# VectorE folds its fields into four running totals; the sum over fields reads 20 scaled fields and the totals

### Which function is being tuned?

```python
def _L0_rec_ref(inputs, f0, f1, f2):            # inputs (1024, 39, 16)
    xk = x0 = inputs
    outs = []
    for W in [f0, f1, f2]:                      # (39*39,128), (128*39,128), (128*39,128)
        b, f, d = x0.shape
        g = xk.shape[1]
        z = jnp.einsum('bfd,bgd->bfgd', x0, xk).reshape(b, f * g, d)
        cur = jnp.einsum('bpd,pm->bmd', z, W)
        outs.append(cur)
        xk = cur
    return jnp.sum(jnp.concatenate(outs, axis=1), axis=-1)      # (b, 384)
e = jnp.stack([tbl_0[ids[:, 0]], ...], axis=1)
h = jnp.concatenate([_L0_rec_ref(e, f0, f1, f2), dense_ctx], axis=1)
h = jnp.maximum(h @ W_top1 + b_top1, 0.0)
h = jnp.maximum(h @ W_top2 + b_top2, 0.0)
y = h @ W_top3
```

### What does the change do?

VectorE takes units 1, 3, 5, 7 and 9 (19 fields), ScalarE takes units 0, 2, 4, 6 and 8 (20 fields). VectorE no longer writes each of its fields to a place of its own. It works field by field, one instruction of 128 columns each: the first four fields start four totals, and each later one is multiplied and added into one of these totals in turn. The totals lie behind ScalarE's 20 fields in `scaled`, which holds 12 pairs in place of 20; a tile `room`, which nothing uses, keeps the rest of the space. The sum over fields reads 24 places in place of 40. The two halves of the sum stand behind VectorE's first and third unit. A few other VectorE and ScalarE tasks are put at new steps of the slot, `hid2` lies in the other copy of `scaled`, and the clearing of the empty place goes.

```diff
--- before.py
+++ after.py
@@ -38,7 +38,7 @@
 
 UNITS = -(-FIELDS // 4)
 RING = 5
-VECTOR_UNITS = (2, 5, 8)
+VECTOR_UNITS = (1, 3, 5, 7, 9)
 SCALAR_UNITS = tuple(u for u in range(UNITS) if u not in VECTOR_UNITS)
 BY_VECTOR = CHUNKS
 SPLIT_EVERY = 2
@@ -57,23 +57,26 @@
 FIRST_LAYER_AT_FIRST = {1: {4: 0, 6: 1, 8: 2}, 2: {0: 3, 1: 4, 2: 5, 4: 6}}
 FIRST_LAYER_AT = ({4: 0, 7: 1}, {1: 2, 4: 3, 7: 4}, {1: 5, 3: 6}, {})
 HIGH_X1_AT = (2, 6)
-LOW_X1_AT = (2, 4)
-SUM_X1_AT = (3, 4)
+LOW_X1_AT = (2, 8)
+SUM_X1_AT = (3, 8)
 TURN_X0R_AT = {1: (0, 5), 2: (4, 5), 3: (8, 5), 0: (12, 5)}
 COPY_X0R_AT = {1: (0, 6), 2: (4, 6), 3: (8, 6), 0: (12, 6)}
 
 GRAM_AT = {i: ((i + 2) % SLOTS, 3) for i in range(SLOTS)} | {1: (4, 4), 2: (4, 8)}
-COPY_GRAM_AT = {i: ((i + 2) % SLOTS, 6) for i in range(SLOTS)} | {0: (4, 1), 1: (4, 6), 2: (4, 9)}
+COPY_GRAM_AT = {i: ((i + 2) % SLOTS, 6) for i in range(SLOTS)} | {0: (4, 2), 1: (4, 6), 2: (4, 8)}
 THIRD_LAYER_FROM = (1, 8)
-COPY_S3_AT = (3, 4)
+COPY_S3_AT = (3, 8)
 X2_RING = 4
 SPREAD_RING = 4
 
 
 
 
-PAIRS = (FIELDS + 1) // 2
-EMPTY_PLACE = FIELDS
+SCALED_FIELDS = tuple(f for u in SCALAR_UNITS for f in range(4 * u, min(4 * u + 4, FIELDS)))
+CHAINS = 4
+PAIRS = (len(SCALED_FIELDS) + CHAINS) // 2
+VECTOR_FIELDS = FIELDS - len(SCALED_FIELDS)
+SUM_BEHIND = {1: 0, 5: 1}
 
 
 def turn_x0r_at(g, first):
@@ -128,6 +131,7 @@
         x1h = sb("x1h", [128, 2, GROUP_COLS], F32R)
         x1l = sb("x1l", [128, 2, GROUP_COLS], F32R)
         scaled = sb("scaled", [128, 2, PAIRS, CROSS, 2])
+        sb("room", [128, 2, (FIELDS + 1) // 2 - PAIRS, CROSS, 2])
         x2 = sb("x2", [128, X2_RING, CROSS])
         spread = sb("spread", [128, SPREAD_RING, FIELDS + 1, SLOT_B])
         gram = sb("gram", [128, FIELDS + 1, TILE_B])
@@ -155,7 +159,7 @@
         Sl = (S0l, W1l[:, 0:3 * 512].rearrange("p (c n) -> p c n", c=3))
 
         hid1 = scaled[:, 0, 0:8, :, :].rearrange("p (k c) m j -> p k (c m j)", k=HID1 // 128)
-        hid2 = scaled[:, 0, 8:12, :, :].rearrange("p (k c) m j -> p k (c m j)", k=HID2 // 128)
+        hid2 = scaled[:, 1, 0:4, :, :].rearrange("p (k c) m j -> p k (c m j)", k=HID2 // 128)
         hid1h = W1h[:, 3 * 512:3 * 512 + 2048].rearrange("p (k n) -> p k n", k=HID1 // 128)
         hid1l = W1l[:, 3 * 512:3 * 512 + 2048].rearrange("p (k n) -> p k n", k=HID1 // 128)
         y = x2[:, 0, 0:TILES]
@@ -170,7 +174,7 @@
                   + [(dense3_raw[:, 1, :], dense3[:, 1, :], dense3[low_context, 1, :], low_context)])
 
         SPLIT_HIGH_AT = {11: (0, 1), 12: (2, 3), 13: (4, 5, 6), 14: (7, 8), 15: (9, 10)}
-        SPLIT_LOW_AT = ((12, 3), (12, 4), (13, 3), (13, 4), (14, 2), (14, 3), (14, 4), (15, 2))
+        SPLIT_LOW_AT = ((12, 6), (12, 8), (13, 6), (13, 8), (14, 4), (14, 6), (14, 8), (15, 4))
 
 
         w0_a = shifted[0:PAIR_ROWS, 0, 0:CHUNKS, 0:CROSS]
@@ -189,7 +193,7 @@
         w1_low = sem("w1_low")
         w0_summed = sem("w0_summed")
         ones_set = sem("ones_set")
-        empty_set = sem("empty_set")
+        field_added = sem("field_added")
         idx_in = sem("idx_in")
         idx_made = sem("idx_made")
         stored = sem("stored")
@@ -210,7 +214,6 @@
         x1_low = sem("x1_low")
         unit_made = sem("unit_made")
         scalar_scaled = sem("scalar_scaled")
-        vector_scaled = sem("vector_scaled")
         x2_summed = sem("x2_summed")
         spread_made = sem("spread_made")
         gram_made = sem("gram_made")
@@ -232,7 +235,6 @@
         y_out = sem("y_out")
 
         NS = len(SCALAR_UNITS)
-        NV = len(VECTOR_UNITS)
 
         def product_made(n, o):
             if isinstance(n, int) and n * CHUNKS + o < BY_VECTOR:
@@ -248,7 +250,7 @@
         def scaled_before(u, slot):
 
             if u in VECTOR_UNITS:
-                return vector_scaled, slot * NV + VECTOR_UNITS.index(u) + 1
+                return field_added, slot * VECTOR_FIELDS + min(4 * VECTOR_UNITS.index(u) + 4, VECTOR_FIELDS)
             return scalar_scaled, slot * NS + SCALAR_UNITS.index(u) + 1
 
         def tiles(eng, body):
@@ -422,7 +424,6 @@
                     pool.tensor_copy(high, whole).then_inc(tower_high, 1)
 
             pool.memset(x0r[:, :, :, FIELDS:FIELDS + 1], 1.0).then_inc(ones_set, 1)
-            pool.memset(scaled[:, :, EMPTY_PLACE // 2, :, EMPTY_PLACE % 2], 0.0).then_inc(empty_set, 1)
             pool.wait_ge(idx_in, 32)
             make_idx(0, 0)
             emb_free(0, 0)
@@ -492,7 +493,7 @@
                     act.wait_ge(ones_set, 1)
                 else:
 
-                    act.wait_ge(vector_scaled, (n - 1) * SLOTS_G * NV)
+                    act.wait_ge(field_added, (n - 1) * SLOTS_G * VECTOR_FIELDS)
                     act.wait_ge(spread_made, (n - 1) * SLOTS_G)
                 nc.scalar.activation(x0r[:, g % 2, :, 0:FIELDS],
                                      misc_ps[:, 0:SLOTS_G * FIELDS].rearrange("p (j f) -> p j f", f=FIELDS),
@@ -512,7 +513,7 @@
                 a, b = unit_fields(u)
                 act.wait_ge(unit_made, slot * UNITS + u + 1)
                 for f in range(a, b):
-                    pair, j2 = divmod(f, 2)
+                    pair, j2 = divmod(SCALED_FIELDS.index(f), 2)
                     last = nc.scalar.activation(scaled[:, i % 2, pair, :, j2],
                                                 ring[u % RING][:, (f - a) * CROSS:(f - a + 1) * CROSS],
                                                 ACT.Copy, scale=x0r[:, g % 2, j, f:f + 1])
@@ -653,21 +654,25 @@
 
                     dve.wait_ge(x2_summed, 2 * (slot - 1))
                 dve.wait_ge(unit_made, slot * UNITS + u + 1)
-                q = a // 2
-                nc.vector.tensor_tensor(scaled[:, i % 2, q:q + 2, :, :].rearrange("p q m j -> p q j m"),
-                                        ring[u % RING][:].rearrange("p (q j m) -> p q j m", q=2, j=2),
-                                        x0r[:, g % 2, j, a:b].rearrange("p (q j) -> p q j", j=2).unsqueeze(3)
-                                        .to_broadcast([128, 2, 2, CROSS]),
-                                        ALU.mult).then_inc(vector_scaled, 1)
+                for f in range(a, b):
+                    added = 4 * VECTOR_UNITS.index(u) + f - a
+                    pair, j2 = divmod(len(SCALED_FIELDS) + added % CHAINS, 2)
+                    total = scaled[:, i % 2, pair, :, j2]
+                    made = ring[u % RING][:, (f - a) * CROSS:(f - a + 1) * CROSS]
+                    if added < CHAINS:
+                        nc.vector.tensor_scalar(total, made, x0r[:, g % 2, j, f:f + 1], None, ALU.mult).then_inc(field_added, 1)
+                    else:
+                        if f == a:
+                            dve.wait_ge(field_added, slot * VECTOR_FIELDS + added)
+                        nc.vector.scalar_tensor_tensor(total, made, x0r[:, g % 2, j, f:f + 1], total,
+                                                       ALU.mult, ALU.add).then_inc(field_added, 1)
 
             def sum_x2(t, i, half):
 
                 slot = t * SLOTS + i
                 if half == 0:
-                    if isinstance(slot, int) and slot == 0:
-                        dve.wait_ge(empty_set, 1)
                     dve.wait_ge(scalar_scaled, (slot + 1) * NS)
-                    dve.wait_ge(vector_scaled, (slot + 1) * NV)
+                    dve.wait_ge(field_added, (slot + 1) * VECTOR_FIELDS)
                     if not isinstance(slot, int) or slot >= X2_RING:
                         dve.wait_ge(gram_made, slot - X2_RING + 1)
                 cols = slice(64 * half, 64 * half + 64)
@@ -700,11 +705,11 @@
                         dve.wait_ge(x0r_copied, t * GROUPS + g + 1)
                     before = not (first and i == 0)
                     tb, ib = (t, i - 1) if i else (t - 1, SLOTS - 1)
-                    for step in range(5):
-                        if step in (0, 2, 4):
+                    for step in range(2 * len(VECTOR_UNITS) - 1):
+                        if step % 2 == 0:
                             scale_unit(t, i, VECTOR_UNITS[step // 2])
-                        elif before:
-                            sum_x2(tb, ib, step // 2)
+                        elif before and step in SUM_BEHIND:
+                            sum_x2(tb, ib, SUM_BEHIND[step])
                         if (i, step) == COPY_S3_AT and not first:
                             copy_s3(t - 1)
                         if g + 1 < GROUPS or left:
```

### What does the profiler show before the change?

How to read it: one execution, slowest core, us unless ns; L and a number is a source line. 1 busy time by engine, 2 the same in 40 slices (tenths; PEclk the granted TensorE clock), 3 DMA queues, 4 the chain that set the end, 5 groups by cost and what they waited for, 6 DMA issues and landing times. The chain is left out here.

```text
span 1299.2 us, 21325 instructions
## 1 busy us (share of the span) xinstructions
PE 1271.1 (98%) x5748; PEld 995.5 (77%) x5748; DVE 1016.4 (78%) x769; ACT 1016.8 (78%) x3667; POOL 920.2 (71%) x962
## 2 busy tenths in 40 slices
PE   6899999999999999999999999999999999999998
PEld 6567778777787777877787777877778777877777
DVE  2578986789878887789867898788877898678991
ACT  1578886788878888788877888788887888678951
POOL 7688988788848887588866888488875888552200
PEclk9999999999999999999999999999999999999999
DMA  6515332223322222123220232312212222200100
GB/s 184 137 11 149 70 69 70 65 70 71 70 68 41 66 65 47 61 70 70 70 69 2 70 69 70 68 41 64 67 47 61 70 70 70 68 1 1 40 17 1
DMA packets 161932, 80.91 MB, mean 62 GB/s; under 512 B 139706, under 2 KB 146208, under 8 KB 161600
## 3 DMA queue, kind: packets, MB, share of 16 engines
q1 hardware_dynamic: 151460, 77.31, 22.9%
q0 software_dynamic: 10240, 2.58, 2.4%
q10 hardware_dynamic: 156, 0.24, 0.1%
HBM read 71.89 MB, written 8.20 MB: 62 GB/s over the span
## 5 line engine op out<-in xcount | busy, mean ns | idle before, releaser
L516 ACT ACTIVATE scaled<-ring,x0r 128x128 f32<-128x128 f32 x3456 | 961.9, 442 | 210.6 <-PE ring L811 202.1
L674 DVE TENSOR_REDUCE x<-scaled 128x64 f32<-128x2560 f32 x256 | 719.0, 2809 | 0.1
L807 PE MATMUL ring<-W1h,x1h 128*128 128x512 f32 (+1 forms) x1280 | 574.7, 449 | 6.5 <-DVE scaled L657 3.8
L811 PE MATMUL ring<-W1h,x1l 128*128 128x512 f32 (+1 forms) x1280 | 498.2, 389 | 0.0
L808 PE MATMUL ring<-W1l,x1h 128*128 128x512 f32 (+1 forms) x1280 | 497.5, 389 | 0.0
L657 DVE TENSOR_TENSOR scaled<-ring,x0r 128x512 f32<-128x512 f32 x384 | 263.9, 687 | 225.6 <-PE ring L811 219.8
L365 POOL DMA_INDIRECT emb<-in_tables,idx x320 | 310.1, 969 | 79.9 <-issue 74.2
L807 PEld LDWEIGHTS ring<-W1h,x1h 128*128 128x128 f32 x1280 | 240.9, 188 | 88.9 <-issue 21.4
L374 POOL TENSOR_TENSOR shifted<-shifted 117x512 f32<-117x512 f32 (+1 forms) x217 | 280.8, 1295 | 13.0 <-DMA shifted<-rows 11.6
L808 PEld LDWEIGHTS ring<-W1l,x1h 128*128 128x128 f32 x1280 | 241.8, 189 | 61.2 <-issue 20.7
L811 PEld LDWEIGHTS ring<-W1h,x1l 128*128 128x128 f32 x1280 | 240.7, 188 | 53.4 <-DVE x1l L637 0.4
(11 more groups left out here) (75 smaller groups left out, 448.5 us busy)
## 6 DMA issues: line engine op xcount, KB each, us to landing
shifted<-rows SPq DMA_DIRECT2D x64, 468.0 KB
shifted<-rows SPq DMA_DIRECT2D x32, 702.0 KB
shifted<-rows SPq DMA_DIRECT2D x93, 78.0 KB
rows<-emb SPq DMA_DIRECT2D x96, 72.0 KB
emb<-in_tables,idx POOLq DMA_INDIRECT x320
W<-in_w SPq DMA_DIRECT2D x2, 2496.0 KB, 13.0
WT_raw<-in_wt SPq DMA_DIRECT2D x1, 768.0 KB, 4.5
rows<-emb SPq DMA_DIRECT2D x32, 18.0 KB
```

The source lines that it names most:

```text
L516: last = nc.scalar.activation(scaled[:, i % 2, pair, :, j2], ring[u % RING][:, (f - a) * CROSS:(f - a + 1) * CROSS], ACT.Copy, scale=x0r[: ...
L674: nc.vector.tensor_reduce(x2[:, i % X2_RING, cols], scaled[:, i % 2, :, cols, :].rearrange("p q m j -> p m q j"), AX.XY, ALU.add).then_inc ...
L807: nc.tensor.matmul(dst, x1h[:, g % 2, c], W1h[:, w], start=True, stop=False)
L811: nc.tensor.matmul(dst, x1l[:, g % 2, c], W1h[:, w], start=False, stop=True).then_inc(unit_made, 1)
```

### How fast was the old version?

| | |
|---|---|
| median of 3 runs | 1303.5 us (1300.73 to 1304.8) |
| profiled execution's own time | 1301.06 us |
| its span in the trace | 1299.2 us |
| TensorE matmul busy | 1271.1 us, 98%, 5748 instructions |
| VectorE busy | 1016.4 us, 78%, 769 instructions |
| ScalarE busy | 1016.8 us, 78%, 3667 instructions |
| GpSimd busy | 920.2 us, 71%, 962 instructions |
| granted TensorE clock, mean | 0.998 |

### What was expected?

The prediction took TensorE to bound the kernel, its work unchanged, so only its waits could shrink: 1303.5 us less 3 us in the last tile and 2 us in the body gave 1298.5 us, range 1291 to 1315.

### Faster or slower?

Run time went up by 3.6%.

The changed kernel took 1349.88 us (1348.93 to 1351.65) against 1303.1 us: 1.0362 times as long, 95% interval 1.0341 to 1.0383. That is 46.8 us more, where 1298.5 us had been forecast and 1315 us was the end of the range.

The account below looks back on a forecast made before the run.

Parts of the forecast that it names:

- the price: VectorE's 19 single-field operations of 128 elements per slot: 0.20 us each, 3.9 us; with both sums 7.2 us, as before.
- the room: From 621.12 to 656.90 us TensorE was busy 35.72 of 35.78 us, while VectorE had 5.1 us to spare.
- The gain that was forecast: TensorE's waits shrink as units come free sooner: 3 us in the last tile, 2 us in the body.
- The half-sum's price: VectorE's sum over 12 pairs instead of 20, 1536 elements: 1.67 us each, 3.3 us for both in a slot.
- ScalarE was off the path: ScalarE, with 20 fields instead of 27 at 0.26 us each, saves 1.9 us per slot without setting the time.
- The way to the slower side that was named: Multiply-adds with a scalar from memory cost 0.30 us: VectorE 37.4 us per group, about 1343 us; chance of slower 0.20.

### Why was the prediction wrong?

The forecast was 1298.5 us, a gain of 5 us; the changed kernel took 1349.88 us, 46.8 us more than the kernel before.

**The main cause.** In the changed kernel VectorE multiplies and adds its 19 fields of a slot one by one. These single-field operations read their scalar (x0's column) from memory (SBUF) and cost 0.26 us each. With a constant in the instruction instead (x0's factor left out for these fields), and nothing else changed, they took 0.20 us each (281 ns long in place of 343) and the kernel took 1302.45 us, against 1302.65 us for the kernel before in the same series: the whole loss was gone. The Trainium skill's page "Vector Engine (DVE) Microarchitecture Reference", section "Measured stream behaviour on trn2", gives built-in operations 1.0417 ns per column and about 75 ns each. For 128 columns that makes an estimate of 0.21 us. The trace agrees where the scalar is a constant (0.20 us); where it is read from memory the trace shows 0.26 us, and there the measurement decides.

**The first step that failed: the price.** The forecast gave each single-field operation 0.20 us. This came from the spacing of operations of 512 and of 2560 elements, of which none took a scalar per partition from memory. Elements and start-up were right; the scalar's 0.06 us was missing. It is paid 19 times a slot. To this came 0.11 us for each unit that follows another directly, since its first operation waits for the end of all before it. With a wait of each multiply-add for its own total only, the kernel took 1340.27 us, 9.6 us less.

**The second step that failed: the room.** The forecast counted 5.1 us of spare VectorE time per group of four slots, 35.78 us long. By that count even 0.26 us an operation would have fitted: 76 operations at 0.26 us, 8 half-sums at 1.66, 1.2 us for the first layer's result and 8 waits of 0.11 make 35.1 us. But the group is uneven. TensorE's slot without first-layer matmuls lasted 7.40 us, and in it and the next VectorE was already busy 17.08 of 17.23 us before the change. After it they took 8.10 and 10.71 us in place of 7.40 and 9.83, and the other two slots did not change. From its last wait to the last release that TensorE waited for, VectorE ran 27 single-field operations: 27 x 0.06 = 1.6 us, about the 1.58 us lost there. Of the 31 passages from group to group 17 lost that much; out of the seven groups with a third layer, whose last slot takes 10.23 us, only 0.3 us was lost. Into five of these groups it was 2.4 to 2.7 us, and 4.3 us in and just before the last group, which makes up for it. Two cuts of half a microsecond show how sharp the place is. A half-sum shortened by 0.53 us ahead of that release saved 13.2 us (1336.69 us); the first layer's sum shortened by 0.5 us just behind it saved nothing that can be told from noise (1348.39 us). An extra operation of 0.93 us per group in a slot where VectorE waits cost nothing measurable either (1351.83 us).

**The gain that was forecast**, 3 us in the last tile and 2 us before it from units freed sooner, did not exist even at the forecast's price: with constants the time equalled the one before (ratio 0.9998, 0.9986 to 1.001). Weight loads' waits for VectorE (20.6 us against 17.8) stayed, while matmuls themselves waited only 2.8 us for it. The first three slots of the last group took 24.7 us against 24.8.

**What was right.** TensorE's work did not change (5748 matmuls in both), and the kernel moved through its waits. The half-sum's price held, 1.66 us from start to start against 1.67. ScalarE was off the path: its busy time fell by 208.2 us, 1.6 us a slot, for nothing; the forecast's 1.9 us a slot was a little high, as 7 fields at its 0.26 us make 1.8. The way to the slower side that was named, dearer multiply-adds, was the true one, with 1343 us for 0.30 us each. That this came near was luck: too high a price made up for spreading the load over a whole group.

**What was ruled out.** The number of operations, signals and waits, and the new order of tasks, are the same in the kernel with constants, which lost nothing. The totals as such: with them but VectorE's old three units the kernel took 1312.8 us, a loss of 10 us. The new division of units without totals took 1345.94 us, since blocks and the longer sum give VectorE about the same 8.5 us per slot as in the changed kernel. That is above TensorE's shortest slot, 7.40 us, and the two slots cannot take it. So it is VectorE's time per slot that slows the kernel, however it is spent. VectorE's operations being slowed by GpSimd's work on SBUF: they take 343 ns on average with and without a tensor operation of GpSimd beside them.

### What carries over to other kernels?

Take the room of a second engine from the shortest slots of the engine that bounds, one by one and next to each other, not from the mean over a period: here five banks and two copies of `scaled` did not carry the work into the two slots of a group that had 5.0 us of room. Before cutting one block operation into many with a scalar each, price them from an operation that also reads its scalar from memory; a slope taken from block operations leaves out the part that is paid per instruction. And to learn where an engine's work counts, cut the same small amount on both sides of the last release that the bounding engine waits for.

### What did the hardware show that was not expected?

- Reading the scalar from memory in place of the instruction made a VectorE operation of 128 elements 62 ns longer (343 against 281 ns) and 0.06 us further apart, for the product and for the multiply-add alike. The second tensor operand of the multiply-add cost nothing beside it.
- A wait of VectorE for its own preceding operation cost 0.11 us (eight operations in 2.19 us, in 2.07 us when each waits for one four back).
- The added sum of two weight tiles in SBUF, 512 elements, took 927 ns on average, where the kernel's own subtraction of the same size from SBUF at its start took 698 ns. It goes with what GpSimd does meanwhile: the 4 of 32 that overlap none of its tensor operations took 680 to 685 ns, the others 706 to 1623 ns. Some of GpSimd's operations of 1.29 us took 1.73 to 1.75 us there, where none takes over 1.33 us in the changed kernel. The changed kernel's multiply-adds, which read one operand from PSUM, take 343 ns on average with and without such overlap.
